# Layer 0: zero points subtracted later, the integer-weight buffer released a pass sooner, and the first part in another order

**Trace summary.** One profiled execution on the slowest core, in us unless ns is written; L12 is line 12 of the kernel. 1 busy time (PEld: TensorE's weight loads), 2 busy tenths in 40 slices (PEclk: granted clock), 3 DMA queues, 4 the chain that ended last, 5 costly groups with the idle time before them and its releaser, 6 DMA issues.

```text
span 1326.8 us, 20476 instructions
## 1 busy us (share of the span) xinstructions
PE 1186.5 (89%) x7000; PEld 957.9 (72%) x7000; DVE 858.7 (65%) x2371; ACT 623.6 (47%) x1521; POOL 626.5 (47%) x480
## 2 busy tenths in 40 slices
PE   4979889888888889992799999999999999999998
PEld 3767666666666667771577888888888888888886
DVE  5875464555545454746586776767767777777677
ACT  3225646455553646532255454454544544544443
POOL 5696653436353443304446354453544536345251
PEclk9989998899998999995899999999999999999999
DMA  5524330214123121005302011020110201102021
GB/s 184 184 93 128 103 121 33 80 48 143 49 80 112 49 80 65 1 9 198 104 14 80 1 43 38 8 72 1 48 33 9 72 1 48 33 13 68 1 80 64
DMA packets 35766, 85.92 MB, mean 65 GB/s; under 512 B 3664, under 2 KB 4304, under 8 KB 35024
## 3 DMA queue, kind: packets, MB, share of 16 engines
q1 hardware_dynamic: 35664, 84.62, 20.0%
HBM read 74.12 MB, written 10.49 MB: 64 GB/s over the span
## 4 chain that ended last, share of the span: by engine, by line
PE 30%; DVE 8%; ACT 5%; POOL 4%; issue 3%; DMA 2%; DVEq 0%; ACTq 0%; POOLq 0%
PE c_gp L143 7%; PE c_gp L145 7%; PE c_gp L144 7%; ACT c_pr L1456 4%; DVE c_cross L1552 3%; PE c_gp L1396 3%; POOL c_w_l L1694 2%; DMA c_w_raw<-in_w 2%; PE c_s_ps L1369 2%; PE c_t_ps L1386 2%; DVE c_p_l L1591 1%; PE c_gp L1400 1%; DVE c_pr L1584 1%; POOL c_q_rot L1704 1%; DVE c_q_rot L1559 1%
## 5 line engine op out<-in xcount | busy, mean ns | idle before, releaser
L143 PE MATMUL c_gp<-xnT_h,c_w_h 128*128 128x512 f32 x384 | 156.0, 406 | 9.2 <-POOL c_w_l L1694 9.2
L145 PE MATMUL c_gp<-xnT_h,c_w_l 128*128 128x512 f32 x384 | 152.7, 398 | 0.0
L144 PE MATMUL c_gp<-xnT_l,c_w_h 128*128 128x512 f32 x384 | 152.7, 398 | 0.0
L874 DVE TENSOR_TENSOR a_pT_l<-a_t_ps,a_pT_h 128x384 f16<-128x384 f32 x128 | 71.2, 556 | 115.3 <-ACT a_pT_h L728 113.0
L1694 POOL TENSOR_TENSOR c_w_l<-c_w_raw,c_w_h 128x512 fp32r<-128x512 f32 x80 | 103.7, 1301 | 71.3 <-ACT c_w_h L1431 71.3
L1456 ACT ACTIVATE c_pr<-c_pr,c_negm 128x128 f32<-128x128 f32 (+1 forms) x256 | 113.0, 443 | 41.5 <-DVE c_negm L1574 41.2
L722 ACT ACTIVATE a_pr<-a_pr,a_negm 128x128 f32<-128x128 f32 (+1 forms) x256 | 98.4, 448 | 70.8 <-DVE a_negm L868 70.7
L1704 POOL TENSOR_TENSOR c_q_rot<-c_q_rot,c_cross 128x512 f32<-128x512 f32 x64 | 82.8, 1294 | 82.2 <-DVE c_q_rot L1559 82.0
L728 ACT CAST a_pT_h<-a_t_ps 128x384 f16<-128x384 f32 x128 | 60.4, 472 | 126.8 <-PE a_t_ps L638 126.8
L1552 DVE TENSOR_TENSOR c_cross<-c_gp,c_sin 64x512 f32<-64x512 f32 x160 | 110.2, 689 | 4.7 <-PE c_gp L145 1.1
L143 PE MATMUL c_gp<-c_w_h,c_oT_h 128*128 128x512 f32 x256 | 105.0, 410 | 8.3 <-DVE c_v_l L1563 8.1
(11 more groups left out here) (181 smaller groups left out, 3266.8 us busy)
## 6 DMA issues: line engine op xcount, KB each, us to landing
c_w_raw<-in_w SPq DMA_DIRECT2D x80, 256.0 KB, 2.7
a_raw_z<-in_gu_z SPq DMA_DIRECT2D x14, 512.0 KB, 3.8
a_raw_s<-in_gu_s SPq DMA_DIRECT2D x14, 512.0 KB, 3.7
a_raw_w<-in_gu_w SPq DMA_DIRECT2D x14, 512.0 KB, 3.8
a_qk<-qk SPq DMA_DIRECT2D x4, 1024.0 KB, 4.8
a_raw_z<-in_dn_z SPq DMA_DIRECT2D x7, 512.0 KB, 3.8
a_raw_s<-in_dn_s SPq DMA_DIRECT2D x7, 512.0 KB, 3.7
a_raw_w<-in_dn_w SPq DMA_DIRECT2D x7, 512.0 KB, 3.8
```

The source lines that it names most:

```text
L143: pe.matmul(out, lh, rh, start=(k == ks[0]), stop=False)
L144: pe.matmul(out, lh, rl, start=False, stop=False)
L145: last = pe.matmul(out, ll, rh, start=False, stop=(k == ks[-1]))
```

**Old kernel.**

| | value |
|---|---|
| time, median of 3 | 1325.76 us (1325.44 to 1330.81) |
| the profiled execution's own time | 1328.62 us |
| its span | 1326.8 us |
| share of the span: PE, DVE, ACT, POOL | 89%, 65%, 47%, 47% |
| PE busy in 250 to 350, 350 to 450, 450 to 550 us | 85.52, 87.41, 88.68 us of 100 |
| DVE busy in the same three | 53.62, 49.42, 55.04 us of 100 |
| POOL busy in the same three | 43.61, 40.83, 49.53 us of 100 |
| granted clock in the same three | 0.97, 0.93, 0.97 |
| PE busy in 80 to 120 us (end of the first part) | 30.46 us of 40, clock 0.91 |
| DVE waiting for the weights' DMA at the subtraction, 0 to 640 us | 30.1 us (11 times, gate and up), 22.4 us (6 times, down) |
| one subtraction on DVE, median | 1226 ns |
| one dequantising pass on POOL, median | 2383 to 2392 ns |
| a weights load from issue to landing, median | 3.8 us |

**Computes.**

```python
x = L0_attn_hidden_states
xn = _layernorm(x, axis=-1)
s = _L0_attn_ref(xn, Wqkv, q_ln_w, q_ln_b, k_ln_w, k_ln_b, Wout)
g = _silu(_L0_ffn_ref(xn, gate_w, gate_z, gate_s, up_w, up_z, up_s, down_w, down_z, down_s))
x = x + s * g
xn = _layernorm(x, axis=-1)
s = _L1_attn_ref(xn, wq, wk, wv, wo)
g = _silu(_L1_ffn_ref(xn, weight_real, bias))
x = x + s * g

# in _L0_ffn_ref
def dequantize(imatrix, scales, zeros, group_size, out_dtype):
    rs = jnp.repeat(scales, group_size, axis=0)
    rz = jnp.repeat(zeros, group_size, axis=0)
    return ((imatrix.astype(rs.dtype) - rz.astype(rs.dtype)) * rs).astype(out_dtype)
gate = silu(dot(x, gate_proj)); up = dot(x, up_proj)
return dot(gate * up, down_proj)

# in _L0_attn_ref
qkv = jnp.clip(jnp.einsum('bsd,ed->bse', hidden_states, Wqkv), -8.0, 8.0)
q, k, v = jnp.split(qkv, [512, 1024], axis=-1)
q, k = _layer_norm(q, q_ln_w, q_ln_b), _layer_norm(k, k_ln_w, k_ln_b)
```

**Patch.** It does four things, all in layer 0.

- The plan puts the subtraction of a job 4 positions after the `mul` of the job before (it was 2 after its `lo`, which stands one after `mul`), and `mulh` no sooner than 4 positions after the `lo` of the job before. Job 1 is now also in the plan; before, it was done in the first part.
- `mul` writes its result over the scales instead of over the weights, and `lo` reads it there. So the weights buffer is free after `mul`, and the scales buffer after `lo`; the loads wait accordingly.
- In the first part, the centring of q and k is a function of its own, for the first tile after the moments of others; the dequantisation of job 0 moves from sequence 1 to sequence 2, the staging of the first octet moves ahead within sequence 2, and x tile 4 is loaded earlier.
- The low half of v for the last sequence moves behind the first masks of the loop.

No part of the diff touches the Silu or where it is kept.

```diff
+DMA_LAG = 4
-    previous = 3
+    product, split = -4, -4
     for j, (kind, n) in enumerate(jobs):
-        if j < 2:
+        if j < 1:
             continue
...
-        q = max(previous + 2, 0)
+        q = max(product + DMA_LAG, 0)
         events.setdefault(q, []).append(("sub", j))
-        q = max(q + 1, free)
+        q = max(q + 1, free, split + DMA_LAG)
+        where = []
         for op in ("mulh", "mul", "lo"):
             while q in used:
                 q += 1
             events.setdefault(q, []).append((op, j))
             used.add(q)
+            where.append(q)
             q += 1
-        previous = q - 1
-        assert previous < need, (kind, n, previous, need)
+        product, split = where[1], where[2]
+        assert split < need, (kind, n, split, need)
...
-                pool.tensor_tensor(w, w, raw_s[:, :], ALU.mult).then_inc(deq, 1)
+                pool.tensor_tensor(raw_s[:, :], w, raw_s[:, :], ALU.mult).then_inc(deq, 1)
...
-                pool.tensor_tensor(lo, w, hi.bitcast(F32), ALU.subtract).then_inc(deq_lo, 1)
+                pool.tensor_tensor(lo, raw_s[:, :], hi.bitcast(F32), ALU.subtract).then_inc(deq_lo, 1)
...
-            def load_raw_zs(j):
+            def load_z(j):
                 if j >= 1:
                     sp.wait_ge(subbed, j)
                 sp.dma_start(raw_z[:, :], raw_source(j)[1]).then_inc(rz_loaded, 16)
+            def load_s(j):
+                if j >= 1:
+                    sp.wait_ge(deq_lo, j)
+                sp.dma_start(raw_s[:, :], raw_source(j)[2]).then_inc(rs_loaded, 16)
+            def load_raw_w(j):
                 if j >= 1:
                     sp.wait_ge(deq, j)
-                sp.dma_start(raw_s[:, :], raw_source(j)[2]).then_inc(rs_loaded, 16)
-            def load_raw_w(j):
-                if j >= 1:
-                    sp.wait_ge(deq_lo, j)
...
@@ vector, first part @@
                 clip(b, 0, 0)
                 moments(b, 0, 0)
+                if b:
+                    centre(b, 0, 0)
...
-                value_lo(b, 0)
                 clip(b, 2, 1)
-                value_lo(b, 1)
+                if b < B - 1:
+                    value_lo(b, 0)
+                    value_lo(b, 1)
...
-                if b == 0:
+                if b == 1:
                     dequant_sub(dve, 0)
-                if b == 2:
-                    dequant_sub(dve, 1)
...
+                if s == 0:
+                    value_lo(B - 1, 0)
+                    value_lo(B - 1, 1)
...
@@ gpsimd, first part @@
-                if b == 3:
-                    dequant(pool, "mulh", 1)
-                    dequant(pool, "mul", 1)
...
-                if b == 3:
-                    dequant(pool, "lo", 1)
+                if b == 2:
+                    for j in range(SK):
+                        for c in range(2):
+                            stage_lo(0, j, c)
+                if b == 2:
+                    for op in ("mulh", "mul", "lo"):
+                        dequant(pool, op, 0)
```

More of the change, by code:

```diff
@@ L231, in plan_dequant @@
     used = set()
-    previous = 3
+    product, split = -4, -4
     for j, (kind, n) in enumerate(jobs):
-        if j < 2:
+        if j < 1:
             continue
         if kind == "gu":
-            free = at["U", n - 2, 1][-1] + 1
+            free = at["U", n - 2, 1][-1] + 1 if n >= 2 else 0
             need = at["G", n, 0][0]
@@ L450, in load_raw_zs @@
                 sp.dma_start(raw_z[:, :], raw_source(j)[1]).then_inc(rz_loaded, 16)
+            def load_s(j):
                 if j >= 1:
-                    sp.wait_ge(deq, j)
+                    sp.wait_ge(deq_lo, j)
                 sp.dma_start(raw_s[:, :], raw_source(j)[2]).then_inc(rs_loaded, 16)
@@ L456, in load_raw_w @@
                 if j >= 1:
-                    sp.wait_ge(deq_lo, j)
+                    sp.wait_ge(deq, j)
                 dst = raw_w[:, :] if JOBS[j][0] == "gu" else raw_w[:, :].rearrange("p (o n) -> p o n", o=GI)
@@ L484, in _ @@
             load_x(3)
-            for n in range(4, 8):
-                load_w(n)
+            load_w(4)
+            load_w(5)
+            load_x(4)
+            load_w(6)
+            load_w(7)
             sp.dma_start(lnw[:, :, :], d["lnw"].partition_broadcast(P)).then_inc(const_loaded, 16)
@@ L490, in _ @@
                 load_w(n)
-            load_x(4)
             load_x(5)
@@ L495, in _ @@
             sp.dma_start(rel[:, :], d["rel"]).then_inc(rel_loaded, 16)
-            load_raw_zs(0)
+            load_z(0)
             load_raw_w(0)
+            load_s(0)
             store_qk(0)
@@ L502, in _ @@
             store_qk(1)
-            load_raw_zs(1)
+            store_qk(2)
+            load_z(1)
             load_raw_w(1)
-            store_qk(2)
+            load_s(1)
             store_qk(3)
-            load_raw_zs(2)
-            load_raw_w(2)
             for s, slot in enumerate(PLAN):
@@ L511, in _ @@
                     for op, j in DEQUANT.get(3 * s + p, ()):
+                        if op == "sub" and j + 1 < len(JOBS):
+                            load_z(j + 1)
                         if op == "mul" and j + 1 < len(JOBS):
-                            load_raw_zs(j + 1)
+                            load_raw_w(j + 1)
                         if op == "lo" and j + 1 < len(JOBS):
-                            load_raw_w(j + 1)
+                            load_s(j + 1)
                     for use in done[s][p]:
@@ L771, in _ @@
                     weight_hi(13)
+                if b == 2:
+                    for j in range(SK):
+                        for c in range(2):
+                            stage_hi(0, j, c)
                 if b == B - 1:
@@ L784, in _ @@
                     weight_hi(15)
-                if b == 2:
-                    for j in range(SK):
-                        for c in range(2):
-                            stage_hi(0, j, c)
             late = []
@@ L838, in moments, with centre @@
                 dve.tensor_scalar(qk_ve[:, m:m + 1], qk_mv[:, m, 1:2], EPS, None, ALU.add).then_inc(qk_shift, 1)
-                if n == 0:
+            def centre(b, c, j):
+                m, x = 2 * c + j, (qf, kf)[c][:, j, :]
+                if b == 0 and c == 0 and j == 0:
                     dve.wait_ge(lnw_ready, 2)
@@ L942, in _ @@
                     weight_lo(9)
+                    ln.dve_norm(dve, t)
+                    centre(b, 0, 0)
+                centre(b, 0, 1)
                 if more:
-                    ln.dve_norm(dve, t)
+                    if b:
+                        ln.dve_norm(dve, t)
                     stats(t + 1)
@@ L950, in _ @@
                 moments(b, 1, 0)
+                centre(b, 1, 0)
                 clip(b, 1, 1)
                 moments(b, 1, 1)
+                centre(b, 1, 1)
                 if more:
@@ L1033, in _ @@
                 weight_lo(n)
+            rstd(0, 0, 0)
+            ln.pool_rstd(pool, 4)
             pool.wait_ge(const_loaded, 32)
@@ L1036, in _ @@
                 pool.tensor_tensor(lnw[:, m, :], lnw[:, m, :], inv_slope[:, :], ALU.mult).then_inc(lnw_ready, 1)
-            rstd(0, 0, 0)
+            rstd(0, 0, 1)
             for n in range(10, 12):
                 weight_lo(n)
-            ln.pool_rstd(pool, 4)
-            rstd(0, 0, 1)
             bias(0, 0, 0)
@@ L1075, in _ @@
                     weight_lo(15)
[L1076 to L1082, removed]
             late, later = [], []
```

**Predicted.** The prediction took TensorE's instruction order as nearly the limit in layer 0's attention loop (busy 85 to 89 us of every 100). It summed 1326 - 21 (loop) - 4 (first part) = 1301 us, 8 times in 10 between 1286 and 1314.

**Outcome.** Faster: a run takes 2.9% less time than it did.

| | before | after |
|---|---|---|
| time, median | 1325.78 us (1325.44 to 1330.81, 4 runs) | 1289.23 us (1287.13 to 1290.23, 4 runs) |
| ratio, 95% interval | | 0.9714 [0.9688, 0.9740] |
| span of the profiled execution | 1326.8 us | 1288.4 us |
| first scores of the loop start at | 106.0 us | 102.15 us |
| the loop ends (table load that opens the part behind it) | 600.47 us | 562.06 us |

The kernel became 36.6 us faster by the medians, and all of the 38.4 us between the two profiled spans lies in layer 0. What follows is the same to 0.01 us, so layer 1 can be left out.

The account below looks back on a forecast made before the run.

Parts of the forecast that it names:

- 21 us from the loop: Layer 0's attention loop: most of TensorE's 29.8 us of waits for VectorE's low halves would go, minus 21 us.
- 4 us from the first part: First part: waits of 9.4 us (TensorE, staged tiles) and 20.7 us (ScalarE, deviations) shrink; half counted, minus 4 us.
- the mechanism in the loop: Loop: earlier buffer release (about 2.4 us) and later subtraction let the 3.8 us load land before VectorE comes.
- about a quarter: Loop: part of the 29.8 us kept for waits with other causes or reappearing behind a loaded GpSimd or VectorE.
- a joint role: Loop: release after the second product and subtraction four positions behind it together remove the load wait; one 21 us term.
- The way to the other side: Loop: TensorE waits for late split weights, 2.4 us in each of 20 jobs; about 1349 us; chance of slower 0.02.

Follow-up runs that it names:

- the longer hold on VectorE: The kernel after, plus five scratch 128x512 multiplications on VectorE behind each of the loop's 20 zero-point subtractions: 1413.15 us, ratio 1.0665 to the kernel before.

**Why the prediction was right, and what it missed.**

The forecast was 1301 us (1286 to 1314), made of 21 us from the loop and 4 us from the first part; 1289.23 us was measured. The direction, the range and the mechanism in the loop held. The sum was short by 12 us, and two of its steps did not go as told: it left out the clock, and it counted a gain in the first part that the kernel's time does not show.

**The main cause.** VectorE stood at the zero-point subtraction until a weights load landed, 52.5 us in 17 subtractions, and the low halves of the turned probabilities stood behind it, which TensorE's next transposes need. With the new first part and the weights buffer freed one GpSimd pass sooner, but the dequantising steps at their old distances, the kernel took 1289.32 us, as after the full change; with both loop changes and the old first part it took 1286.72 us, and with the new first part alone 1325.62 us. With the loads in time but VectorE held 47.6 us by scratch work, the kernel was back at 1325.58 us. So it is VectorE's standing, in order, that cost the time. After the full change no subtraction waits for a load, and TensorE's wait for the low halves is 4.5 us.

**The loop's idle time: right in size, in part by luck.** The forecast took 21 us from TensorE's waits (29.8 us of waits for the low halves; 8.8 us of them, called about a quarter, kept back). TensorE was idle 22.12 us less in the loop, but as a balance of other terms. The wait for the low halves fell by 25.3 us; that for the octet's outputs fell by 8.1 us, which the sum had at nothing; and that for the tiles staged by GpSimd grew by 10.7 us, where the forecast had those 8.8 us for all waits that stay or come back.

**The clock: the step that failed.** The sum had no term for the busy time, as if TensorE's matmuls took the same time whatever it waits. The same 3177 matmuls of the loop took 431.94 us before and 419.50 us after, 12.44 us less, which is the size of the whole miss. The loop spent 54.6 us at the lower clock before and 28.2 us after. The profile before had the sign: granted clocks of 0.93 to 0.97 over the loop. Stretched out, the clock went from 1.00 to a mean of 0.76 in the 7 us right behind a 2.36 us wait, and 13 of the 15 waits of 2.1 us or more have matmuls of 0.63 us instead of 0.40 right behind them. In five kernels of this study the busy time went with the idle time: 419.7, 420.1 and 421.4 us at 38 to 46 us idle, 432.8 us at 62 us, 450.0 us at 133 us. The Trainium skill ("TensorE: Matmul & The Clock Gate", section "What's actually happening") tells of a gate that halves the array's clock from 2.4 to 1.2 GHz by how busy the engine has lately been; the rows of this case agree with the two levels. By the same rows the idle time removed here was worth its length and about half as much again (12.44 us beside 22.12 us); between the kernel after and the longer hold on VectorE it was a third (30.5 us beside 92.8 us).

**The first part: a step that failed behind a number that looks right.** The forecast counted 4 us, half of what TensorE waited for the staged tiles, because it would have other projections to do meanwhile. The first scores did start 3.85 us sooner, but not for that reason. TensorE's wait of 6.7 us for the staged tiles became one of 7.4 us just before those projections: the three GpSimd passes of the first job, which now stand behind the staging, held up k's deviations, and with them ScalarE, VectorE's low halves of v and the clip of q that TensorE needs. ScalarE's waits for the deviations only moved from q to k (31.8 us in all in that stretch before, 30.6 us after). What became shorter was TensorE's wait for the layer norm, most of it in the first 60 us, from 18.0 to 12.3 us, which the forecast did not name; these 5.7 us, less some 2 us of waits that grew, are nearly the whole lead. Which of the moves in the first part did it was not tested. And the lead was given back, for the part of the dequantisation that left the first part came into the first steps of the loop: with the new first part alone the lead was 1.4 us at step 3 and gone at step 6, and the kernel took 1325.62 us beside 1325.25 us before. TensorE's wait for staged tiles two steps into the loop grew from 2.7 to 4.9 us.

**Which half of the change does it.** The forecast gave the early release and the later positions a joint role. Either does most of it: 36 us for the release alone, 28 us for the positions alone, 36.6 us together. They overlap, for both shorten the same wait of VectorE. The later positions remove the last 18 us of VectorE's waits, but TensorE was idle 40.4 us in the loop with or without them.

**The way to the other side** (GpSimd's work coming too close to its use, 2.4 us in each of 20 jobs) did not come about: the waits of TensorE after list none for the split weights.

**What to carry to other kernels.**

Look at what stands behind a waiting instruction on an engine that works in order: the wait of a side task for its load costs what the main task's instructions behind it lose. Free a single buffer at its last reader and write the result elsewhere, here over the scales, before adding buffers or moving work; short waits that are left may cost nothing, as 18.0 us in 13 waits did here. When waits of TensorE are removed, size the busy time too, at the granted clock that the stretches behind those waits show, and when work is moved out of an early part, ask what it costs where it arrives.

**What the runs showed of the hardware.**

- A VectorE multiplication of 128x512 with its inputs in SBUF took 0.68 to 2.77 us, though the work was the same each time. Where GpSimd began a 128x1024 pass of SBUF tiles beside it, two took 3.44 us together and the pass 2.73 us instead of 2.39 us: one of the two multiplications then took about as long as the pass. The Trainium skill ("SBUF — State Buffer", section "SBUF: two separate sides") says that a VectorE operation with two SBUF inputs and a GpSimd operation that reads SBUF take a shared pair of ports in turn, each for its whole length; the rows agree. Work added to VectorE in an experiment has to be sized by its mean in place.
- The clock of TensorE fell behind short waits, one of them of 1.72 us (in the kernel after, ending at 256.71 us; mean clock 0.68 in the 5.3 us behind it), and came back within a few microseconds, with matmuls of 0.63 us in between. Of the waits of 2.1 us or longer not every one did it: 13 of 15 before, 6 of 8 after. What decides between them stays open.
